# Order of the key products, of ScalarE's sign passes and of the last hidden product in an eight-core decoder layer

## The edit

The first four units of the keys are made by a new function: in each chunk, for both column blocks, the high part of the weights first with the context's high and low parts, then the weights' low part; the wait for the low part stands in the middle. The rest of the keys stays as it was. The signs of pieces 11 and 12 move ahead of the transposed-probability copy of unit 13, in the attention; those of 13 and 14 follow piece 8 and the first tile's quantisation; 9, 10 and 15 come among the GELUs of the second tile. TensorE makes the first two of four chunks of the first tile's last hidden block ahead of the second tile's transposes, the other two behind them. No arithmetic is added or removed.

```diff
--- before.py
+++ after.py
@@ -56,7 +56,7 @@
 F_HOME = (SLOTS - 2, SLOTS - 1, 0, 1)
 F_ROUND = [F_SLOT[:n].count(slot) for n, slot in enumerate(F_SLOT)]
 F_BEFORE = [max([m for m in range(n) if F_SLOT[m] == F_SLOT[n]], default=None) for n in range(4 * NF)]
-Q_ORDER = tuple(range(16))
+Q_ORDER = (0, 1, 2, 3, 4, 5, 6, 7, 11, 12, 8, 13, 14, 9, 10, 15)
 Q_ON_POOL = (0, 1, 2, 3, 4, 5, 11, 12, 6, 7, 13, 14, 8, 9, 10, 15)
 assert sorted(Q_ON_POOL) == sorted(Q_ORDER)
 LO_ON_POOL = (13, 15)
@@ -760,7 +760,7 @@
                      (exp, 3), (exp, 4), (f_sign, 0), (pt_copy, 3), (exp, 5), (o_copy, 0), (exp, 6), (f_sign, 1),
                      (pt_copy, 5), (exp, 7), (o_copy, 1), (exp, 8), (f_sign, 2), (pt_copy, 7), (exp, 9), (o_copy, 2), (f_sign, 3), (exp, 10), (f_sign, 4),
                      (pt_copy, 9), (exp, 11), (o_copy, 3), (exp, 12), (pt_copy, 11), (r_copy, 0), (exp, 13), (f_sign, 5),
-                     (pt_copy, 12), (exp, 14), (f_sign, 6), (f_sign, 7), (pt_copy, 13), (o_copy, 5), (exp, 15), (x2_copy, 0), (pt_copy, 14), (pt_copy, 15), (o_copy, 6), (r_copy, 1))
+                     (pt_copy, 12), (exp, 14), (f_sign, 6), (f_sign, 7), (f_sign, 11), (f_sign, 12), (pt_copy, 13), (o_copy, 5), (exp, 15), (x2_copy, 0), (pt_copy, 14), (pt_copy, 15), (o_copy, 6), (r_copy, 1))
             table(ACT.Gelu)
 
             def x_quant(t, halves=(0, 1)):
@@ -796,10 +796,11 @@
             act.activation(cr[:, 0, :], cn[:, 0, :], ACT.Identity, bias=magic[:TT, 0:1], scale=cs[:, 0, 23:24]).then_inc(f_xr_act, 1)
             r_column(0)
             f_sign(8)
+            f_sign(13)
             x_quant(0, (0,))
             r_row(0)
             x_quant(0, (1,))
-            f_sign(9)
+            f_sign(14)
             gelu(0, 0)
             x2_copy(1)
             gelu(0, 1)
@@ -808,17 +809,14 @@
             x_quant(1)
             r_row(1)
             gelu(0, 3)
+            f_sign(9)
+            gelu(1, 0)
             f_sign(10)
-            gelu(1, 0)
-            f_sign(11)
             gelu(1, 1)
-            f_sign(12)
             gelu(1, 2)
-            f_sign(13)
             gelu(1, 3)
-            f_sign(14)
+            f_sign(15)
             h_quant(0, 2)
-            f_sign(15)
             h_quant(0, 3)
             h_round(1, 1)
             h_quant(1, 1)
@@ -1159,15 +1157,25 @@
                 if c == CC - 1:
                     m.then_inc(k_full, 1)
 
+            def first_products(n, c):
+                units = (2 * n, 2 * n + 1)
+                hi, lo, _ = weight("wk", n)
+                cols = [slice(j * 128, (j + 1) * 128) for j in range(2)]
+                pe.wait_ge(*k_hi_made(n, c))
+                for j, u in enumerate(units):
+                    pe.matmul(P[:, RING[u], 0:K_WIDE[0]], hi[:, c, cols[j]], c_hi[:, c, K_HALF[0]], start=c == 0, stop=False)
+                    pe.matmul(P[:, RING[u], 0:K_WIDE[0]], hi[:, c, cols[j]], c_lo[:, c, K_HALF[0]], start=False, stop=False)
+                pe.wait_ge(*k_lo_made(n, c))
+                for j, u in enumerate(units):
+                    m = pe.matmul(P[:, RING[u], 0:K_WIDE[0]], lo[:, c, cols[j]], c_hi[:, c, K_HALF[0]], start=False, stop=c == CC - 1)
+                    if c == CC - 1:
+                        m.then_inc(k_full, 1)
+
             for c in range(CC):
                 pe.wait_ge(c_lo_done, c + 1)
-                pe.wait_ge(*k_lo_made(0, c))
-                key_products(0, c)
-                key_products(1, c)
+                first_products(0, c)
             for c in range(CC):
-                pe.wait_ge(*k_lo_made(1, c))
-                key_products(2, c)
-                key_products(3, c)
+                first_products(1, c)
             for c in range(CC):
                 pe.wait_ge(c_lo_done, CC + c + 1)
                 for u in (4, 5):
@@ -1460,15 +1468,17 @@
                 pe.wait_ge(x2_done, t + 1)
                 pe.transpose(P[0:65, Z_BANK[t], 0:TT], rx[:, t, 0:65], idn[:TT, :TT]).then_inc(f_rr_full, 1)
 
-            def hidden(t, n):
+            def hidden(t, n, chunks=range(KC)):
                 tile = slice(t * TT, (t + 1) * TT)
                 if n == 0:
                     pe.wait_ge(wf_q, max(quantised(i)[1] for i in range(NF)))
                 out_ = P[:TT, H_BANK[t][n], :]
-                for c in range(KC):
+                for c in chunks:
                     if n == 0 and c % (KC // 2) == 0:
                         pe.wait_ge(f_xt, 2 * t + 2 * c // KC + 1)
                     pe.matmul(out_, xq_t[:, c, tile], w1_q[:, c, h_cols(n)], start=c == 0, stop=False)
+                if KC - 1 not in chunks:
+                    return
                 if n == 0:
                     pe.wait_ge(f_rr, t + 1)
                     pe.wait_ge(b1_row_in, 48)
@@ -1496,9 +1506,10 @@
             turned_r(0)
             for n in range(NH - 1):
                 hidden(0, n)
+            hidden(0, NH - 1, range(KC // 2))
             turned_x(1)
             turned_r(1)
-            hidden(0, NH - 1)
+            hidden(0, NH - 1, range(KC // 2, KC))
             for n in range(NH - 1):
                 hidden(1, n)
             turned_h(0, 0)
```

## The computation

```python
# per core: x (224, 512), context (750, 384); 8 heads of 64
k = context @ Wk                                    # 384 -> 512
...
def act_quant(x):
    scale = 127.0 / clip(max(abs(x), axis=-1), EPS)
    return clip(round(x * scale), -128, 127), scale
def weight_quant(w):
    scale = 1.0 / clip(mean(abs(w)), EPS)
    return clip(round(w * scale), -1, 1), scale     # ternary weights
def qlinear(x, w, b):
    xq, sx = act_quant(x); wq, sw = weight_quant(w)
    return einsum(xq, wq) / (sx * sw) + b
h = gelu(qlinear(layernorm(x, gamma, beta), w1, b1))   # 512 -> 2048
out = x + qlinear(h, w2, b2)                           # 2048 -> 512
```

## The kernel as it stood

| | us |
|---|---|
| median of 3 runs | 170.26 (170.15 to 171.47) |
| profiled execution's own time | 169.89 |
| its span, slowest core | 168.1 (all cores 166.8 to 168.1) |
| TensorE matmul busy | 160.2 (95%) |
| VectorE busy | 113.8 (68%) |
| ScalarE busy | 114.2 (68%) |
| GpSimd busy | 72.5 (43%) |
| granted TensorE clock, by core | 0.996 to 1.0 |

### Profiler output for the unedited kernel

The page is one execution under the profiler, slowest core; times in us unless marked ns, Lnnn a source line. Parts: engine busy times, 40 slices in busy tenths (PEclk is TensorE's granted clock), DMA queues, the critical chain, the costliest instruction groups (busy, mean ns, idle before and its releaser), DMA issues.

```text
span 168.1 us, 3087 instructions; the slowest of 8 cores (166.8 to 168.1 us)
## 1 busy us (share of the span) xinstructions
PE 160.2 (95%) x1114; PEld 132.1 (79%) x1114; DVE 113.8 (68%) x240; ACT 114.2 (68%) x203; POOL 72.5 (43%) x78
## 2 busy tenths in 40 slices
PE   7989999999999999999999999999999998999791
PEld 7979999976899998787789978888885774567460
DVE  0479994999943699876351678777871882988731
ACT  4367675293375868799935796779778475989930
POOL 2832501972379750600030679997022125229200
PEclk9999999999999999999999999999999999999999
DMA  5999999999899999998668928999994003000003
GB/s 89 226 250 312 341 295 283 313 245 189 295 326 240 306 309 344 336 312 322 193 232 212 387 83 231 297 311 134 236 291 178 0 4 106 19 0 4 0 8 101
DMA packets 11711, 35.12 MB, mean 209 GB/s; under 512 B 1848, under 2 KB 3520, under 8 KB 11584
## 3 DMA queue, kind: packets, MB, share of 16 engines
q1 hardware_dynamic: 11664, 34.93, 69.9%
q10 hardware_dynamic: 32, 0.00, 0.0%
HBM read 34.43 MB, written 0.47 MB: 208 GB/s over the span
## 4 chain that ended last, share of the span: by engine, by line
PE 65%; ACT 6%; DVE 4%; issue 1%; DVEq 0%
PE psum L72 8%; PE psum L74 8%; PE psum L73 8%; PE psum L1382 7%; PE psum L1369 6%; PE psum L1348 4%; PE psum L1326 4%; PE psum L1409 4%; ACT w_q L695 4%; PE psum L1352 3%; PE psum L1490 3%; PE psum L1237 2%; PE psum L1227 2%; DVE w_lo L836 1%; ACT h_g L785 1%
## 5 line engine op out<-in xcount | busy, mean ns | idle before, releaser
L640 ACT ACTIVATE w_hi<-w_raw 128x1024 fp32r<-128x1024 f32 (+1 forms) x18 | 18.4, 1036 | 13.0 <-DMA w_raw<-in_w_split 12.9
L836 DVE TENSOR_TENSOR w_lo<-w_raw,w_hi 128x1024 fp32r<-128x1024 f32 x16 | 22.2, 1396 | 2.6 <-ACT w_hi L640 2.6
L972 DVE TENSOR_REDUCE small<-psum 112x1 f32<-112x750 f32 x16 | 14.9, 937 | 7.7 <-PE psum L1352 7.7
L736 ACT ACTIVATE prob<-psum,small 112x750 f32<-112x750 f32 x16 | 14.2, 885 | 6.5 <-DVE small L972 6.4
L72 PE MATMUL psum<-xt_hi,w_hi 128*128 128x224 f32 x64 | 17.9, 280 | 0.0
L73 PE MATMUL psum<-xt_lo,w_hi 128*128 128x224 f32 x64 | 17.6, 274 | 0.0
L74 PE MATMUL psum<-xt_hi,w_lo 128*128 128x224 f32 x64 | 17.6, 274 | 0.0
L573 POOL TENSOR_SCALAR f_raw<-f_raw,wq_inv 128x1024 f32<-128x1024 f32 x12 | 13.3, 1120 | 8.5 <-DVE o_f L1006 5.2
L691 ACT ACTIVATE f_raw<-f_raw 128x1024 f32<-128x1024 f32 x16 | 16.7, 1047 | 0.1
L695 ACT ACTIVATE w_q<-f_raw,magic 128x1024 bf16<-128x1024 f32 x12 | 13.6, 1144 | 0.0
L1369 PE MATMUL psum<-idn,prob 112*125 112x112 f32 x96 | 13.2, 273 | 0.1
(11 more groups left out here) (180 smaller groups left out, 428.3 us busy)
## 6 DMA issues: line engine op xcount, KB each, us to landing
f_raw<-in_w_ffn SPq DMA_DIRECT2D x28, 512.0 KB, 9.5
w_raw<-in_w_split SPq DMA_DIRECT2D x19, 512.0 KB, 9.0
w_raw<-in_w_ffn SPq DMA_DIRECT2D x4, 512.0 KB, 9.1
tab<-in_xpos SPq DMA_DIRECT2D x2, 896.0 KB, 11.8
dmat<-pw_scr SPq DMA_DIRECT2D x1, 1127.0 KB, 12.1
wq_f<-in_w_split SPq DMA_DIRECT2D x2, 512.0 KB, 12.3
w_raw<-in_w_split SPq DMA_DIRECT2D x6, 128.0 KB, 5.8
ctx_raw<-in_ctx_t SPq DMA_DIRECT2D x3, 188.0 KB, 4.8
```

The source lines that it names most:

```text
L640: act.activation(flat(w_hi, n), flat(w_raw, n), ACT.Copy).then_inc(w_hi_done, 1)
L736: act.activation(prob[:, u % PROB_SLOTS, :], score_row(u), ACT.Exp, bias=negmax[:, t, h:h + 1], accum_out=rsum[:, t, h:h + 1]).then_inc(ex ...
L836: dve.tensor_tensor(flat(w_lo, n), flat(w_raw, n), raw(flat(w_hi, n)), ALU.subtract).then_inc(w_lo_dve, 1)
L972: dve.tensor_reduce(negmax[:, t, h:h + 1], score_row(u), AX.X, ALU.max, negate=True).then_inc(max_done, 1)
```

## Expected

ScalarE's chain of waits, with six sign passes, was taken to bound the tail from 149 to 158 us, TensorE close behind. Gains 1.35 + 0.32 + 0.41 = 2.1 us, taken as 2.0, gave 168.2 us, range 167.5 to 169.3.

## On the chip

New time over old: 0.9883, so faster.

| | before | after |
|---|---|---|
| median, us | 170.20 (169.82 to 171.47, 6 runs) | 168.33 (167.66 to 169.22, 6 runs) |
| spans of the 8 cores in the profiled execution, us | 166.8 to 168.1 | 164.5 to 166.8 |
| profiled execution's own time, us | 169.89 | 168.62 |

The ratio is 0.9883 with a 95% interval of 0.984 to 0.9927: the change made the kernel faster by 1.2%, some 2.0 us, with 1.2 to 2.7 us inside the interval.

What follows compares the result with a forecast made beforehand.

Steps and rivals of the forecast that it cites:

- Nothing was counted for the front: Key products at the start: third chunk's 0.59 us wait shortens by about a third of a microsecond, lost waiting for context; 0 counted.
- Three passes go where ScalarE idles, at no cost: Sign passes: two before the copy (2.66 us idle, about 2.2 us of work), one before the quantisation at 142.26 (1.78 us idle).
- ScalarE gains 3 us and TensorE can give back only its gaps: Tail: ScalarE's part some 3 us shorter; TensorE gives back only 1.35 and 0.32 us before the first tile's down products.
- The size of the sum: Tail: TensorE's waits of 1.35, 0.32 and 0.41 us make 2.1 us of gain, taken as 2.0.
- TensorE then runs without gaps to its end: Tail, after the three waits are filled: TensorE has no further idle time up to its end.
- some tenths for VectorE: Second tile: VectorE's maximum, scale and rounding come within some tenths of TensorE, so 2.0 us is taken for 2.1.
- The cut of the hidden block: Before the second tile: two chunks of the last hidden block fill TensorE's 0.41 us wait.
- The way to the other side: Attention: two signs overrun their gap (margin half a microsecond), delay copy, transposes and norm by a microsecond; 171.3 us, no separate chance.

## Afterwards

### Why the prediction was right

**The main cause.** Ahead of the change, ScalarE set the pace from 149 to 158 us: six sign passes of 1.04 us each stood between the second tile's GELUs and the first tile's last quantisations, and TensorE waited for it 1.35 us and 0.32 us at the down products of the third and fourth block. The change puts three of the passes into time in which ScalarE idled. With that order alone both waits were gone and the tail, from the first tile's transposes to the last addition, went from 22.98 to 21.50 us; with the whole change it is 21.29 us, 1.69 us shorter on each of the 8 cores. The kernel took 168.33 us for 170.20, and 168.2 was predicted.

**Nothing was counted for the front: no run contradicts it, and its reason holds for some cores only.** The forecast was that the wait of 0.59 us before the third chunk of the first half shortens by a third of a microsecond, and that the wait for the context's second half takes this up. On the slowest core, another one than before, the 0.59 us went altogether, a wait of 0.50 us now stands before the second chunk, and the wait for the second half grew from 0.35 to 0.97 us, so that this half began at 14.20 us for 14.27. With the front's order alone the mean core span was 167.00 and 167.22 us in two series, beside 167.14 and 167.19 us of the kernel before. But the reason was read from the slowest core alone: with the old front only 2 of the 8 cores of that trace wait there by 0.15 us or more. On the four cores that don't wait at all the context's low part was ready 0.28 to 0.65 us before TensorE came to it. In the mean of the 8 cores it was ready 0.25 us before, with the change 0.05 us. So up to 0.2 us could be gained on the mean core, and the spans neither show nor exclude it.

**Three passes go where ScalarE idles, at no cost: right.** Of the three passes two went into the attention and one ahead of the first tile's quantisation, where ScalarE idled 2.66 and 1.78 us. These idle times fell to 0.59 and 0.74 us and are still ended by TensorE. Two passes in a row take 2.08 us from start to start (127.55 to 129.63), 2.2 were allowed for. The Trainium skill, "ScalarE: Activation LUTs", section "What ACT_TABLE_LOAD costs", gives such a pass, with its bias read from an operand, 280 ns + 0.833 ns an element, and lets passes that follow each other overlap by 93 ns. The trace agrees: a pass has 1144 ns in the mean, where an estimate by that page's figures is 1133 for 1024 elements, and passes in a row start every 1.04 us, an overlap of 0.10 us.

**ScalarE gains 3 us and TensorE can give back only its gaps: right.** One pass moved alone shortened the tail by 1.03 us, the whole price of a pass, and left TensorE's two waits at 0.31 and 0.32 us; with all three moved the tail was 1.48 us shorter, so the other two together added 0.45 us. The Trainium skill, "Perfetto Trace Analysis", section "Optimization Strategies", advises to work on those engines that block the matmul engine when it idles; the traces agree as long as such idle time is left: one pass used up 1.03 of the 1.65 us.

**The size of the sum: the step that was off.** The forecast added TensorE's waits, 1.35 and 0.32 us before the down products and 0.41 us before the second tile's transposes, to 2.1, took 2.0, and held that TensorE then runs without gaps to its end. The tail gave 1.69 us. The two gaps at the down products were there and closed; with 0.05 us that each group of products behind a gap took longer, they were worth 1.65 us. Another 0.43 us of products moved ahead of the second tile's transposes. But TensorE now waits twice for VectorE's rounding, at the first transposes of each tile's hidden layer, 0.17 us net each, and the group of products behind the cut hidden block takes 0.05 us more: 1.65 + 0.43 - 0.17 - 0.17 - 0.05 = 1.69. The forecast had allowed some tenths for VectorE and took off only one. The cut of the hidden block, counted as 0.41 us, is worth 0.39 us alone, where it pulls ScalarE's chain forward, and 0.21 us with the sign passes moved: 0.43 us less one wait of 0.17 us and the 0.05 us. VectorE was the term that was sized too small.

**What the clean sum leaves open.** The ratio stands for 2.0 us with an interval of 1.2 to 2.7 us, the tail for 1.69 us. The difference of 0.3 us is within the interval, and nothing in the traces claims it: the first tile's transposes start at 140.93 us before and at 140.92 us after, in the mean of the cores, and the mean span of the 8 cores in the two profiled executions fell by 1.70 us (167.43 to 165.73). In 14 executions of a later series the kernel before had a median of 169.82 us, not 170.20. That the time so nearly met the forecast owes something to this scatter.

**The way to the other side** was that the two passes moved into the attention reach over their gap and delay the copy of the transposed probabilities behind it, with 171.3 us as the price. The margin held: 0.59 us of idle time is left in front of that copy.

### What to carry to other kernels

Where two engines are close behind each other, work taken off the one that leads pays only up to the other's gaps (here 3.1 us taken off gave 1.48): add up these gaps first, and look which third engine comes next, here VectorE with two waits of 0.17 us. Small passes without a near deadline belong where their engine waits for the one that sets the end, and the idle time there, less their duration, is the margin. An earlier start in front of a wait for a transfer is worth nothing on a core that has the wait, unless the transfer moves too; look for the wait on every core, not on the slowest alone.

### What was not expected of the hardware

The tail repeats itself far more closely than the run: within 0.01 us over the 8 cores, before and after, while the same cores reach it up to 1.4 us apart before (140.26 to 141.68 us) and 2.2 us after (139.82 to 141.97 us). So an effect of 0.2 us, as that of the cut hidden block, can be read from one trace, though the interval of a ratio here is 0.4% (0.7 us) to either side.

The group of four products behind an idle gap took 0.05 us more on TensorE (0.91 for 0.86 us, between starts) at both gaps that the change closes, at a granted clock of 1.00. Behind the cut hidden block, where only the weight load had a gap (0.27 us), it took as much.
